# Four transformer layers on one core: PSUM banks assigned by what is free first, small-head quads in pairs, one score bank of four shifted by ScalarE

### What is the reference?

```python
def attend(q, k, v, HD):                       # per head
    sim = einsum('bhnd,bhmd->bhnm', q, k) * HD ** -0.5
    return einsum('bhnm,bhmd->bhnd', softmax(sim, -1), v)
for layer in range(4):                         # norms are modulated by a condition
    h = mod(ln(x)); x = x + attend(h @ Wq, h @ Wk, h @ Wv) @ Wo + bo
    h = mod(ln(x)); x = x + attend(h @ Wq, ctx @ Wk, ctx @ Wv) @ Wo + bo
    h = mod(ln(x)); x = x + gelu(h @ W1 + b1) @ W2 + b2      # layer 2: a * gelu(gate) @ W2
```

### What does the change do?

- The ring places are chosen when the program is built by a small model of when each bank comes free, with assumed lengths, instead of in turn.
- A narrow quad's product with the values is taken for two quads at once, into one bank: the values of the two quads lie in different columns of the 32, with zeros beside them, and the second product adds to the first. Copy, turn and division follow once a pair, the output projection one slot later than before. A third buffer of probabilities lies in a `qk` buffer.
- In a narrow quad VectorE subtracts in three score banks and ScalarE in the fourth, between its two halves of the exponents of the quad before; not in the slot after a GELU. The maximum is stored negated, and added.
- An MLP without a gate that falls among narrow quads goes up in two halves, in consecutive slots: ScalarE copies each half out with its bias, and one GELU over all 1024 columns follows the second. Other MLPs go up whole. The turning of the MLP's norm moves into the slot of its first half.

```diff
+LENGTH = {"mod": 1.2, "heads": 1.0, "heads8": 0.55, "turned": 0.3, ...}
+TAKEN = {"mod": 1.5, "heads": 1.0, "heads8": 0.8, "turned": 1.2, ...}
+WIDE_SCORES, NARROW_SCORES, NARROW_SLOT = 1.0, 0.6, 3.3
 def ring_places():
-        if at + banks > RING:
-            at = 0
-        places[key] = (at, [there[b] for b in range(at, at + banks)])
-        at = (at + banks) % RING
+        at = min((range(r, r + banks) for r in range(RING + 1 - banks)), key=lambda some: max(free[r] for r in some))
+        places[key] = (at, [there[r] for r in at])
+        now = max([now] + [free[r] for r in at]) + LENGTH[key[0]]
+        for r in at:
+            there[r], free[r] = key, now + TAKEN[key[0]]
...
 def attention_out_slot(i):
-    return FIRST[i] + (QUADS + 1 if is_wide(i) else QUADS + 2)
+    return FIRST[i] + (QUADS + 1 if is_wide(i) else QUADS + 3)
-def up_slot(i):
-    return attention_out_slot(i - PAIRS) + 3
+def up_slot(i, half=0):
+    at = attention_out_slot(i - PAIRS) + (3 if GLU[layer_of(i)] else 2)
+    return at + half if in_halves(i) else at
+def in_halves(i):
+    at = attention_out_slot(i - PAIRS) + 2
+    return not GLU[layer_of(i)] and at in QUAD and is_narrow(QUAD[at][0])
+def down_slot(i):
+    return up_slot(i, 1) + 1
 def norm_slot(i):
-    return up_slot(i) - 1 if is_mlp(i) else FIRST[i] - lead(i) - 1
+    return up_slot(i) if is_mlp(i) else FIRST[i] - lead(i) - 1
...
+def shared(n):
+    return n in NARROW_NO and not any(half == 1 or not in_halves(i) for i, half in ups_at(n - 1))
...
+            def shift_last(n):
+                k = QUAD_NO[n]
+                act.wait_ge(top_ready, k + 1)
...
+                for b in range(NB):
+                    last = nc.scalar.activation(shifted[k % 2][:, 3 * NB + b, :], ps[:, SCORE + 3, b * P:(b + 1) * P], ACT.Identity,
+                                                bias=top[k % 2][:, 3 * NB + b:3 * NB + b + 1])
+                last.then_inc(last_shifted_ready, 1)
...
+            def take_up(i, half):
...
+                for u in range(F // 2):
...
+                    nc.scalar.activation(hidden[e % 2][:, f, :], ring(("up", i, half, 0))[:, u * W:(u + 1) * W], ACT.Identity,
+                                         bias=small_part("h_b")[:, at:at + 1]).then_inc(up_copied, 1)
+                if half == 1:
...
+                    nc.scalar.activation(hidden[e % 2][:], hidden[e % 2][:], GELU[layer]).then_inc(hidden_ready, F)
...
             for n in range(START, END):                          # ScalarE
-                if n - 2 in NARROW_NO:
-                    copy_heads8(n - 2)
                 if n - 1 in QUAD:
-                    exponents(n - 1)
+                    exponents(n - 1, 0)
+                if n in SHARED_NO:
+                    shift_last(n)
+                if n - 1 in QUAD:
+                    exponents(n - 1, 1)
+                if pair_end(n - 2):
+                    copy_heads8(n - 2)
...
+                banks = 3 if n in SHARED_NO else 4               # VectorE
...
             def apply_probs8(n):
...
                 for b in range(NB):
-                    for r in range(4):
-                        last = mm(dst[GROUP * r:GROUP * r + GROUP, b * P:(b + 1) * P], v8[e % 2][:, b, 4 * r + q, :],
-                                  probsT[k % 2][:, NB * r + b, :], start=True, stop=True)
-                last.then_inc(heads_ready, 1)
+                    for v in range(2):
+                        cols = slice(9 - 9 * v, 9 - 9 * v + GROUP)
+                        for r in range(4):
+                            last = mm(dst[GROUP * r:GROUP * r + GROUP, b * P:(b + 1) * P], v8[e % 2][:, b, 4 * r + q - 1 + v, cols],
+                                      probsT[PROBS_AT[n - 1 + v]][:, NB * r + b, :], start=(v == 0), stop=(v == 1))
+                last.then_inc(heads_ready, 2)
...
             for n in range(START, END):                          # TensorE
                 if n - 2 in WIDE_NO:
                     apply_probs(n - 2)
-                if n - 2 in NARROW_NO:
-                    apply_probs8(n - 2)
                 if n in QUAD:
                     scores(n)
                 if n - 1 in QUAD:
                     turn(n - 1)
+                if pair_end(n - 2):
+                    apply_probs8(n - 2)
...
-                if n - 2 in NARROW_NO:
-                    turn_heads8(n - 2)
+                if pair_end(n - 3):
+                    turn_heads8(n - 3)
```

More of the change, by code:

```diff
@@ L88 @@
 GLU_MLP = numbered(i for i in MLP_ITEMS if GLU[layer_of(i)])
-START, END = -3, SLOTS + 7
+START, END = -3, SLOTS + 8
 def lead(i):
@@ L134, in narrow_v_at, with pair_end, ups_at, downs_at @@
 def narrow_v_at(n):
-    return [i for i in NARROW_ITEMS if FIRST[i] == n]
+    return [i for i in NARROW_ITEMS if FIRST[i] + 1 == n]
 def back8_at(n):
     return [i for i in NARROW_ITEMS if out_slot(i) == n]
[L142 to L147, removed]
+def pair_end(n):
+    return n in NARROW_NO and QUAD[n][1] % 2 == 1
+def shared(n):
+    return n in NARROW_NO and not any(half == 1 or not in_halves(i) for i, half in ups_at(n - 1))
+def ups_at(n):
+    return [(i, half) for i in MLP_ITEMS for half in range(2) if up_slot(i, half) == n]
+def downs_at(n):
+    return [i for i in MLP_ITEMS if down_slot(i) == n]
 def outs_at(n):
     return [i for i in ATT_ITEMS if out_slot(i) == n]
-OUT_ORDER = [i for n in range(START, END) for i in outs_at(n) + down_at(n)]
+HALVES_MLP = numbered(i for i in MLP_ITEMS if in_halves(i))
+PAIR_NO = numbered(n for n in sorted(QUAD) if pair_end(n))
+PROBS_AT = {n: QUAD_NO[n] % (3 if n in NARROW_NO else 2) for n in sorted(QUAD)}
+PROBS_OF = {n: max((m for m in QUAD if m < n and PROBS_AT[m] == PROBS_AT[n]), default=None) for n in QUAD}
+SHARED_NO = numbered(n for n in sorted(QUAD) if shared(n))
+OUT_ORDER = [i for n in range(START, END) for i in outs_at(n) + downs_at(n)]
 OUT_NO = numbered(OUT_ORDER)
@@ L169 @@
 SCORE, RING_AT, RING = 0, 4, 4
+LENGTH = {"mod": 1.2, "heads": 1.0, "heads8": 0.55, "turned": 0.3, "back8": 0.25, "ctx": 0.3, "ctx_norm": 0.3, "ctx_proj": 0.45,
+          "norm": 0.25, "qk": 0.87, "qk8": 0.87, "back": 0.45, "o8": 0.25, "v": 0.43, "v8": 0.45, "out": 1.8, "up": 0.9}
+TAKEN = {"mod": 1.5, "heads": 1.0, "heads8": 0.8, "turned": 1.2, "back8": 0.8, "ctx": 0.6, "ctx_norm": 0.8, "ctx_proj": 0.8,
+         "norm": 1.0, "qk": 1.6, "qk8": 1.3, "back": 0.9, "o8": 1.5, "v": 0.9, "v8": 1.5, "out": 1.5, "up": 2.5}
+WIDE_SCORES, NARROW_SCORES, NARROW_SLOT = 1.0, 0.6, 3.3
 def ring_places():
-    at, there, places = 0, [None] * RING, {}
+    there, free, places, now = [None] * RING, [0.0] * RING, {}, 0.0
     def place(key, banks=1):
-        nonlocal at
-        if at + banks > RING:
-            at = 0
-        places[key] = (at, [there[b] for b in range(at, at + banks)])
-        for b in range(at, at + banks):
-            there[b] = key
-        at = (at + banks) % RING
+        nonlocal now
+        at = min((range(r, r + banks) for r in range(RING + 1 - banks)), key=lambda some: max(free[r] for r in some))
[3 more added lines that the diff above has]
+            there[r], free[r] = key, now + TAKEN[key[0]]
     place(("mod", 0))
     for n in range(START, END):
+        began = now
         if n - 2 in WIDE_NO:
             place(("heads", n - 2), 2)
-        if n - 2 in NARROW_NO:
-            place(("heads8", n - 2))
+        if n in QUAD:
+            now += WIDE_SCORES if n in WIDE_NO else NARROW_SCORES
         if n - 1 in QUAD:
@@ L218, in ring_places @@
             place(("v8", i))
-        for i in outs_at(n) + down_at(n):
+        for i in outs_at(n) + downs_at(n):
             place(("out", i))
-        for i in up_at(n):
-            for u in range(F // up_group(i)):
-                place(("up", i, u))
+        for i, half in ups_at(n):
+            for u in range(F // 2 if i in GLU_MLP else 1):
+                place(("up", i, half, u))
+        if n in NARROW_NO:
+            now = max(now, began + NARROW_SLOT)
     return places
@@ L345, in ring, with ring_pair @@
         def ring(key):
-            return ps[:, RING_AT + PLACE[key][0], :]
+            return ps[:, RING_AT + PLACE[key][0][0], :]
+        def ring_pair(key):
+            at = RING_AT + PLACE[key][0][0]
+            return ps[:, at:at + 2, :]
         small_loaded = sem("small_loaded")
@@ L427, in taken @@
             if kind == "heads8":
-                return heads8_copied, NARROW_NO[i] + 1
+                return heads8_copied, PAIR_NO[i] + 1
             if kind == "turned":
@@ L438, in taken @@
                 if i in GLU_MLP:
-                    return glu_ready, F * GLU_MLP[i] + key[2] + 1
-                return hidden_ready, F * PLAIN_MLP[i] + up_group(i) * (key[2] + 1)
+                    return glu_ready, F * GLU_MLP[i] + F // 2 * key[2] + key[3] + 1
+                if in_halves(i):
+                    return up_copied, F * HALVES_MLP[i] + F // 2 * (key[2] + 1)
+                return hidden_ready, F * PLAIN_MLP[i] + F // 2 * (key[2] + 1)
```

(91 more changed lines are left out.)

75 lines of the change are left out of this document (42 added, 33 removed).

### What does the profiler show before the change?

One profiled execution on the slowest core, in us unless ns is written; L12 is line 12 of the kernel. 1 busy time (PEld: TensorE's weight loads), 2 busy tenths in 40 slices (PEclk: granted clock), 3 DMA queues, 4 the chain that ended last, 5 costly groups with the idle time before them and its releaser, 6 DMA issues.

```text
span 796.5 us, 23985 instructions
## 1 busy us (share of the span) xinstructions
PE 722.5 (91%) x10024; PEld 590.4 (74%) x10024; DVE 505.5 (63%) x884; ACT 420.5 (53%) x828; POOL 342.4 (43%) x565
## 2 busy tenths in 40 slices
PE   5998988899989899899999999999999989888875
PEld 4776666687778778787878888888888877666664
DVE  4699887675765765656535445546445568889761
ACT  2455666556444444546465454445456457455663
POOL 5245335988877877856502201101102314523311
PEclk9999999999999999999999999999999999999999
DMA  8320000000000020000002000000000000000000
GB/s 323 150 105 5 3 2 2 2 2 2 2 1 3 2 107 2 2 2 2 3 9 99 2 2 2 2 2 2 2 2 1 2 2 2 2 2 2 9 8 14
DMA packets 5673, 17.70 MB, mean 22 GB/s; under 512 B 1472, under 2 KB 3776, under 8 KB 4800
## 3 DMA queue, kind: packets, MB, share of 16 engines
q1 hardware_dynamic: 5568, 16.18, 5.5%
HBM read 15.65 MB, written 0.52 MB: 20 GB/s over the span
## 4 chain that ended last, share of the span: by engine, by line
PE 76%; DVE 10%; ACT 5%; issue 4%; POOL 3%; DMA 0%; ACTq 0%; POOLq 0%; DVEq 0%
PE ps L988 9%; PE ps L1157 8%; PE ps L1100 8%; PE ps L1012 7%; PE ps L1136 7%; PE ps L1101 7%; PE ps L956 5%; PE ps L1036 5%; DVE top L814 4%; PE ps L974 4%; DVE shifted L823 4%; PE ps L965 4%; PE ps L1049 3%; PE ps L1000 2%; PE ps L1120 2%
## 5 line engine op out<-in xcount | busy, mean ns | idle before, releaser
L631 ACT ACTIVATE probsT<-ps 128x512 f32<-128x512 f32 x256 | 139.0, 594 | 270.2 <-PE ps L1012 270.1
L814 DVE TENSOR_REDUCE top<-ps 128x8 f32<-128x1024 f32 x128 | 156.6, 1224 | 45.0 <-PE ps L956 26.7
L823 DVE TENSOR_TENSOR shifted<-ps,top 128x1024 f32<-128x1024 f32 x128 | 156.7, 1224 | 4.4
L517 POOL TENSOR_TENSOR var_eps<-mean_var,epsilon 128x2 f32<-128x2 f32 x48 | 9.5, 199 | 268.8 <-DVE mean_var L773 268.8
L572 POOL TENSOR_TENSOR qk<-unrotated,small_sb 128x512 f32<-128x512 f32 x64 | 80.5, 1279 | 45.4 <-ACT unrotated L704 45.3
L988 PEld LDWEIGHTS ps<-v,probsT 128*64 128x64 f32 x2048 | 65.9, 137 | 38.1 <-DVE by_cos L860 16.0
L988 PE MATMUL ps<-v,probsT 128*64 128x65 f32 x2048 | 73.8, 224 | 20.1 <-DVE by_cos L860 10.1
L1012 PE MATMUL ps<-small_sb,shifted 64*128 64x64 f32 x2048 | 90.2, 228 | 0.6
L888 DVE TENSOR_TENSOR xs<-ps,xs 128x256 f32<-128x256 f32 x48 | 20.4, 424 | 104.7 <-PE ps L1157 86.6
L1012 PEld LDWEIGHTS ps<-small_sb,shifted 64*128 64x128 f32 x2048 | 76.1, 140 | 12.7 <-issue 1.6
L587 POOL TENSOR_SCALAR unrotated<-k,small_sb,zero 128x256 f32<-128x256 f32 x64 | 34.8, 561 | 107.9 <-ACT k L721 107.9
(11 more groups left out here) (108 smaller groups left out, 1317.7 us busy)
## 6 DMA issues: line engine op xcount, KB each, us to landing
wide_w<-weights_dram SPq DMA_DIRECT2D x4, 2048.0 KB, 8.2
w_sb<-weights_dram SPq DMA_DIRECT2D x3, 512.0 KB, 11.9
wide_w<-mod_w_dram SPq DMA_DIRECT2D x1, 1408.0 KB, 10.2
small_sb<-small_dram SPq DMA_DIRECT2D x1, 1233.5 KB, 7.2
w_sb<-weights_dram SPq DMA_DIRECT2D x4, 256.0 KB, 11.0
w_sb<-weights_dram SPq DMA_DIRECT2D x1, 768.0 KB, 13.4
xs<-x_dram SPq DMA_DIRECT2D x4, 128.0 KB, 3.1
out_dram<-xs SPq DMA_DIRECT2D x4, 128.0 KB, 1.8
```

The costliest lines, as they stand in the source:

```text
L631: nc.scalar.activation(probsT[k % 2][:, :, HALF * half:HALF * half + HALF], ring(("turned", n, half)).rearrange("p (j n) -> p j n", n=HALF ...
L814: nc.vector.tensor_reduce(top[k % 2][:].rearrange("p (h b) -> p h b", b=NB), score_blocks(), AX.X, ALU.max).then_inc(top_ready, 1)
L823: nc.vector.tensor_tensor(shifted[k % 2][:].rearrange("p (h b) m -> p h b m", b=NB), score_blocks(), top[k % 2][:].rearrange("p (h b) -> p ...
```

### How fast was the old version?

| | before |
|---|---|
| median of 3 runs | 799.8 us |
| profiled execution, its own time | 798.32 us |
| its span | 796.5 us |
| TensorE matmul busy | 722.5 us (91%) |
| VectorE busy | 505.5 us (63%) |
| ScalarE busy | 420.5 us (53%) |
| GpSimd busy | 342.4 us (43%) |
| the chain that ended last | TensorE 76%, VectorE 10%, ScalarE 5% |

### What did the forecast say?

The prediction took a VectorE-TensorE cycle to set the pace in narrow stages and TensorE to be nearly always busy in wide ones. 799.8 - 10 - 8 - 3 gave about 779 us, taken as 783, range 770 to 797.

### Faster or slower?

Slower: a run takes 4.2% more time than it did.

The changed kernel takes 834.71 us (median of four, 831.0 to 838.49) against 800.9 us on the same chip: a ratio of 1.0424, with a 95% interval of 1.0383 to 1.0465. It is slower. The profiled execution took 831.0 us, its span is 828.9 us.

What follows compares the result with a forecast made beforehand.

Steps and rivals of the forecast that it cites:

- A slot could fall from 3.3 to 3.05 us.: Narrow stages: with about 0.28 us of subtraction taken off VectorE, a slot falls from 3.3 to 3.05 us.
- Two slots at 3.05 and two at 3.6 make 13.3 us for an item.: Narrow stages: an item takes 13.3 us, 0.8 us less; twelve of sixteen items give about 10 us.
- Four MLPs gain 2 us each.: Four items with MLP in halves: up projection split over two slots, GELU wait off banks; 8 us in all.
- The wide stages return 3 us.: Wide stages: choosing banks by what is free first returns about a third of 10.1 us of waits, 3 us.
- The end stays about as long.: End of the program: its length stays about the same.
- The way to a slower kernel that the forecast named: Shared narrow slots: ScalarE reaches the last bank 0.5 us late in each of 58; about 808 us; slower 0.09.

### Why was the prediction wrong?

The forecast was 783 us, faster; measured were 834.71 us, 4.2% slower. The main cause is that the pairs with their later output regroup TensorE's work and leave it waiting: with that part alone (no subtraction on ScalarE, MLPs whole, banks in turn, the MLP norm in its new slot) the kernel took 816.44 us against 798.26, already 2.2% slower (interval 1.7 to 2.6%). In its trace an item (the four quads of one sublayer and pair of sequences) with a context turn took 16.2 us against 14.3. In the last layer an item at full clock took 14.3 against 14.1, and three during which TensorE's clock dropped took 15.6 to 16.9. The rest comes mostly from the MLPs in halves: with these undone alone, the loss fell from 4.2 to 2.8%. Part of both losses arrives as a lower TensorE clock: with its waits filled by repeated work the loss fell to 2.5%, at the mean clock of the kernel before; what then remains is not the clock.

- "A slot could fall from 3.3 to 3.05 us." Right. Ordinary narrow slots take 3.03 to 3.07 us; ScalarE's two pieces take 0.63 us and end before VectorE's 0.96.
- "Two slots at 3.05 and two at 3.6 make 13.3 us for an item." This is the step that failed. The sum counted TensorE's work in a slot and left out what that work waits for. The slot with the output projection takes 4.92 us, because the projection waits for a copy that ScalarE does last, behind the second half of the exponents and the copy of the heads; the next scores, and with them VectorE, wait behind it. An item without MLP in the last layer takes 14.14 us, as before (14.1). With heads turned and copied early this slot took 3.78 us and the kernel about 10 us less. In the first layer the slots that also turn and project the context take 5.2 to 6.4 us against 3.6, so there the items are longer: the later output delays the norms on GpSimd, and TensorE waits up to 1.4 us for the context that GpSimd normalizes behind them, where it did not wait before. In the slots between, TensorE stands idle for up to 1.75 us.
- "Four MLPs gain 2 us each." This was the forecast for splitting an MLP's way up over two slots, and it is wrong in sign. One GELU for both halves keeps two table loads of 1.28 us, and puts 3.6 us on ScalarE right ahead of the exponents, the heads and the copy that the output projection and the following scores need. In the last layer the four slots around one MLP take 23.5 us against 18.8. With MLPs whole the kernel took 822.83 us, about 11.5 us less.
- TensorE's clock was not in the forecast. In the narrow stages, without the end, TensorE had been 82 to 87% busy, and 3 us of the profiled span ran at the lower level, 1.2 GHz (some 14 us in most other executions, from their mean clock of 0.991); after the change it was 73 to 78% busy there, and 41 us did. Repeating work in its waits raised the mean clock of the executions from between 0.959 and 0.975 to between 0.990 and 0.992 and took 14 us off, with no wait removed. The Trainium skill says in "TensorE: Matmul & The Clock Gate", Part 1, that the lower rate is the default and that activity lifts it; the run bears out the second, at 0.992 against 0.975.
- "The wide stages return 3 us." They are 3.3 us shorter, but not for the reason given: with the banks handed out in turn this stretch was shorter still (478.9 us, against 481.4 with the new order and 484.7 before the change). The traces put the gain around the four MLPs of layer 1: three slots there took 28.3 to 27.2 us before, 26.6 to 26.2 after, and 26.5 to 26.2 with the pairs alone and the banks in turn. There the up projection comes a slot earlier, with the norm in its slot; that this is the reason is likely and was not tried by itself.
- "The end stays about as long." From the last layer's second-last item on it is 13.6 us longer (68.3 against 54.7 us). The halves are little of it: with whole MLPs the end still took 66.8 us, at a clock of 0.87 there, as low as the changed kernel's 0.88. With the pairs and the later output alone it took 59.1 us, at 0.90.
- The way to a slower kernel that the forecast named was ScalarE reaching the fourth score bank late in 58 slots. That did not happen: without ScalarE's subtraction the kernel took 832.53 us, no clear difference. Late was a copy for the output, once an item.

With early heads, whole MLPs and filled waits at once, the kernel took 801.51 us against 801.56. So the late copy, the halves and the lower clock account for a loss of this size; the 0.28 us gained in ordinary slots and the 3.3 us of the wide stretch then pay for what remains, the context slots (TensorE still waits 5.0 us for GpSimd there) and the longer end (61.0 us). How much of the pairs' own 2.2% is clock and how much is waiting was not separated.

### What carries over to other kernels?

When work is regrouped over the slots of a software pipeline, price each slot by the longest path through all engines' fixed orders, not by each engine's sum: what stands last on one engine may be what the next slot's first instruction waits for. A gain in three slots can be spent by one late copy in the fourth, on an engine that is half idle. Check also how evenly TensorE stays busy, since here its waits cost once as waits and again in the clock; repeating harmless work in them is a cheap test of that share.

### What was not expected of the hardware?

The clock fell without a long standstill: TensorE was busy 2.40 of 5 us, with its longest wait 1.75 us, and then ran at a mean of 0.66 for 5 us. And the subtraction that made ordinary slots shorter in the changed kernel (3.03 us) made them longer on the kernel before (3.88 against 3.33 us, the whole kernel 838.23 against 798.26 us). There the product, which needs the second half of the exponents, stands ahead of the next scores in TensorE's order and waited 1.57 us for it.
